# Giving clamped session items 128 copies of the last node's row, one for each partition

**Profiler page.** One profiled execution on the slowest core, in us unless ns is written; L12 is line 12 of the kernel. 1 busy time (PEld: TensorE's weight loads), 2 busy tenths in 40 slices (PEclk: granted clock), 3 DMA queues, 4 the chain that ended last, 5 costly groups with the idle time before them and its releaser, 6 DMA issues.

```text
span 11910.1 us, 127526 instructions
## 1 busy us (share of the span) xinstructions
PE 6493.5 (55%) x33706; PEld 5660.0 (48%) x33706; DVE 7822.0 (66%) x18015; ACT 1290.2 (11%) x1188; POOL 7657.7 (64%) x8024
## 2 busy tenths in 40 slices
PE   3012555556555555555455555555555555554667
PEld 3012555555555555555445555555555555552333
DVE  9999999988995555555555555555555555555433
ACT  2433222222220000000000000000000000003223
POOL 0002777777777777777667777777777777774342
PEclk9855777777777777777777777777777777776888
DMA  0000222222222222222322222222222222226887
GB/s 19 0 0 26 54 55 54 53 53 53 54 62 54 54 54 54 54 53 54 90 75 58 59 58 59 58 59 58 58 59 58 59 58 55 54 54 114 182 172 209
DMA packets 801633, 763.19 MB, mean 64 GB/s; under 512 B 520739, under 2 KB 634020, under 8 KB 801190
## 3 DMA queue, kind: packets, MB, share of 16 engines
q0 software_dynamic: 256512, 525.85, 20.0%
q1 hardware_dynamic: 543202, 229.23, 6.8%
q10 hardware_dynamic: 1732, 5.87, 0.1%
HBM read 562.34 MB, written 198.00 MB: 64 GB/s over the span
## 4 chain that ended last, share of the span: by engine, by line
POOL 39%; issue 20%; PE 15%; DMA 14%; DVE 10%; SPq 1%; ACT 1%; POOLq 0%; DVEq 0%; ACTq 0%
POOL room L538 39%; PE banks L639 12%; DMA room<-h_table,edges 5%; DMA room<-in_emb,edges 5%; DMA out_scores<-room 4%; PE banks L718 2%; DVE table L1136 2%; DVE table L1133 2%; DVE table L1167 1%; DVE table L1170 1%; DVE table L1155 1%; SPq L460 1%; DVE room L1406 1%; DVE room L1408 1%; PE banks L581 0%
## 5 line engine op out<-in xcount | busy, mean ns | idle before, releaser
L639 PE MATMUL banks<-room 128*128 128x128 f32 x30464 | 5526.0, 356 | 4164.2 <-DMA room<-h_table,edges 2089.6
L639 PEld LDWEIGHTS banks<-room 128*128 128x128 f32 x30464 | 5093.2, 261 | 4596.5 <-DMA room<-in_emb,edges 1995.4
L1259 DVE TENSOR_TENSOR table<-table,banks 128x256 f32 x7616 | 3138.4, 412 | 3377.7 <-PE banks L639 3350.9
L538 POOL DMA_INDIRECT room<-in_emb,edges x3808 | 3637.4, 955 | 2264.1 <-DMA tile_place<-tile_places 1103.9
L538 POOL DMA_INDIRECT room<-h_table,edges x3808 | 3620.8, 951 | 1234.8 <-issue 1045.8
L1234 DVE TENSOR_SCALAR room<-row_f,edges 128x256 f32<-128x256 f32 x7616 | 3160.4, 415 | 3.4 <-DMA tile_place<-tile_places 3.3
L561 POOL DMA_INDIRECT room<-g_table,room x400 | 398.3, 996 | 603.2 <-PE banks L700 408.6
L718 PE MATMUL banks<-table,room 128*128 (+1 forms) x1184 | 627.3, 683 | 275.8 <-ACT room L933 226.8
L896 ACT ACTIVATE room<-table 128x896 f32 (+1 forms) x42 | 39.8, 949 | 4791.4 <-DVE table L1259 4782.9
L718 PEld LDWEIGHTS banks<-table,room 128*128 128x128 f32 x1184 | 245.3, 217 | 616.4 <-issue 577.7
L602 PE MATMUL banks<-ident,table 128*128 128x128 f32 x208 | 48.3, 421 | 779.3 <-DVE table L1139 772.6
(11 more groups left out here) (182 smaller groups left out, 2770.6 us busy)
## 6 DMA issues: line engine op xcount, KB each, us to landing
out_scores<-room SPq DMA_DIRECT2D x288, 512.0 KB, 2.7
room<-in_emb,edges POOLq DMA_INDIRECT x3808
room<-h_table,edges POOLq DMA_INDIRECT x3808, 2.5
h_table<-table SPq DMA_DIRECT2D x1, 18816.0 KB, 67.9
room<-in_emb SPq DMA_DIRECT2D x98, 192.0 KB, 2.6
g_table<-table SPq DMA_DIRECT2D x1, 18816.0 KB, 67.9
edges<-sorted_edges SPq DMA_DIRECT2D x952, 12.0 KB
tile_place<-tile_places SPq DMA_DIRECT2D x952, 0.0 KB
```

Source lines behind the costliest of these rows:

```text
L538: pool.indirect_dma_start(rows[:, q % 4 * QUARTER + t, :], None, source, bass.IndirectOffsetOnAxis(edges[q // 2][:, at:at + 1], 0),).then_ ...
L639: last = pe.matmul(product_ps(q, t)[:, h * DIM:(h + 1) * DIM], places[:, (q % 2) * QUARTER + t, h * P:(h + 1) * P], rows[:, q % 4 * QUARTE ...
L1259: dve.tensor_tensor(into, into, product_ps(q, t), ALU.add).then_inc(folds[y] if t < QUARTER - 1 else folded[y][q % 4], 1)
```

**Old kernel.**

| what | value |
| --- | --- |
| median of three runs | 11939.9 us |
| profiled execution, time | 11911.91 us |
| profiled execution, span | 11910.1 us |
| scoring stage, first score tile to the end | 10951.65 to 11910.1 us |
| L561 (session gathers), 400 on Pool | 398.3 us busy, 996 ns each |
| L561, from issue to landing, min/median/max | 3.2/11.7/22.9 us |
| L538 (layer 2 gathers), from issue to landing, min/median/max | 2.4/2.5/2.7 us |
| ACT at L933 idle for a store of scores | 462.2 us, 66 times |
| DVE at L1436 idle for a store of scores | 394.1 us, 26 times |
| write of `g_table`, from issue to landing | 67.9 us |

**Computes.**

```python
# r_items: 50 columns of 1024 draws; 45 of them like the first two, 5 like the third
randint((1024,), 1636, 295180), randint((1024,), 472, 299964), ..., randint((1024,), 160, 37447), ...
...
g = _global_item_conv(item_emb, rows, cols, adj_values, LAYERS)    # 37501 x 128
hidden = g[items]                                                  # 1024 x 50 x 128
seq_hidden = jnp.take_along_axis(hidden, alias_inputs[:, :, None], axis=1)
sess = seq_hidden.sum(axis=1)
q = sess @ Wq.T + bq
k = seq_hidden @ Wk.T + bk
v = seq_hidden @ Wv.T + bv
att = jnp.einsum('bd,bld->bl', q, k) / jnp.sqrt(jnp.asarray(DIM, jnp.float32))
w = jax.nn.softmax(att, axis=-1)
sess_emb = jnp.einsum('bl,bld->bd', w, v)
select = W_K * _normalize(sess_emb)
g_norm = _normalize(g)
scores = select @ g_norm.T                                         # 1024 x 37501
```

**Change tried.** The final write of the table leaves out block 293, whose rows are beyond the last node. In its place 128 copies of row 37500 are written from SBUF. An item that is clamped to 37500 gets the index 37504 + its partition's number instead, by three more operations on VectorE between the two layers. Pool and ScalarE wait for both writes.

```diff
+LAST = N_NODES - 1
+COPIES_AT = (BLOCKS - 1) * P
+assert LAST < COPIES_AT
...
             sp.wait_ge(folded[1][3], TURNS)
-            sp.dma_start(g_v, table_b).then_inc(g_written, 16)
+            sp.dma_start(g_v[:, 0:BLOCKS - 1, :], table_b[:, 0:BLOCKS - 1, :]).then_inc(g_written, 16)
+
+            last_row = table_b[LAST % P:LAST % P + 1, LAST // P:LAST // P + 1, :]
+            sp.dma_start(g_table[COPIES_AT:COPIES_AT + P, :].rearrange("(o r) d -> o r d", o=1),
+                         last_row.to_broadcast([1, P, DIM])).then_inc(g_written, 16)
...
-                        pool.wait_ge(g_written, 16)
+                        pool.wait_ge(g_written, 32)
...
-            act.wait_ge(g_written, 16)
+            act.wait_ge(g_written, 32)
...
             done(dve.tensor_scalar(items_f, items_f, 0.0, float(N_NODES - 1), ALU.max, ALU.min))
+            done(dve.tensor_scalar(part_xf[:, 0:1], part_f[:, :], float(COPIES_AT - LAST), None, ALU.add))
+            done(dve.tensor_scalar(match, items_f, float(LAST), part_xf[:, 0:1], ALU.is_ge, ALU.mult))
+            done(dve.tensor_tensor(items_f, items_f, match, ALU.add))
```

**Predicted.** Stores waiting behind slow gathers set the scoring period; after the change Pool would. Saving about 259 us over seven periods and some 6 us on the first landing, less 3 to 5 us added, gave 11680 us, range 11645 to 11760.

**After the run.** The kernel now needs 2.5% less time.

The change takes 11638.74 us (median of four runs, 11635.48 to 11642.40) against 11940.84 us for the kernel before: a ratio of 0.9747, with an interval of 0.973 to 0.9764. On a second occasion it took 11633.67 us against 11917.02 us, a ratio of 0.9762 (0.9746 to 0.9779).

A forecast was written before the change was run, and what follows sets the result against it.

The forecast's parts named there:

- the repeated row: Scoring-stage gathers: about 79% read one table row, taken as why packets take 610 ns against 126 ns in layer 2.
- The way to the other side: Scoring-stage gathers: copies in 64 KB served as slowly as one row, near 610 ns, 11944 us; no chance of its own.
- the slow gathers: Scoring stage: a group's gathers hold 16 engines for 61 us, 13 us at 126 ns, and the stores wait.
- The store traffic: Scoring-stage queues: sharing with stores ruled out as cause, since store packets take 143 ns beside gathers, 144 ns without.
- a fixed price: Scoring-stage gathers: 610 ns per packet, used to give 61 us of engine time per group.
- The period: Scoring of session groups, closing sum to closing sum: from 126.6 us on average to 88 to 90 us.
- 31 us of attention: Scoring loop, from closing sum to Pool's next start: some 31 us, unchanged by the change.
- the first group's landing: Gathers of the first session group: some 6 us saved on their landing.
- The added work: The copies' store, the second wait and three small DVE operations: 3 to 5 us added.
- the saving of a period: Scoring stage: about 37 us saved in each of seven periods, 259 us in all.
- the likeliest case: Whole kernel: 11680 us after the change, with chance 0.94 of being faster.

**Why the forecast was right in its mechanism and short in its size.**

**The cause is the repeated row.** The change spreads the reads of one row over 128 copies. By the ranges of the item numbers about 79% of the gathered rows are the table's last row. Before, a gather packet took 610 ns in the scoring stage, with the copies 130 ns. With the whole change in place but one copy for all partitions the kernel took 11913.1 us, as the kernel before on that occasion (11909.0 us, ratio 1.0003), at 598 ns a packet. With no copies, but with 128 distinct rows of the table standing in for the last row, it took 11629.1 us, at 125 ns. Two neighbouring copies gave 11652.6 us, at 216 ns. So neither the extra write nor the place nor the order of the copies brings the gain. The way to the other side, that 128 copies in one stretch of 64 KB would be served as slowly as one row, did not come about, and the two-copy run shows how far off it was.

These packet times are means over two kinds. In the traces' records of single packets half of a gather's 32 packets carry 4096 bytes, eight rows, and half carry 4 bytes and take 9 ns; the large ones took 1212 ns before (11000 to 11800 us) and 252 ns after (10960 to 11500 us), while store packets of 4096 bytes took 161 and 162 ns.

**How it reached the end.** The prediction said that the slow gathers hold the 16 DMA engines for 61 us a group and that the stores of scores wait for it. The trace of the kernel before, 11210 to 11280 us, in the middle of a group's gathers, shows the engines full (packets, MB, share):

```profile
q0 software_dynamic: 1332, 2.72, 77.7%
q1 hardware_dynamic: 1610, 5.64, 19.8%
```

Together they take 97.5%, and 1332 gather packets in 70 us are 19 per us where Pool issues 25.6. The backlog grows until gathers land 22.9 us after issue; stores issued beside them land as late or later (24.0 us beside 21.7 us in one stretch, 20.2 us beside 14.2 us in another); ScalarE and VectorE sat idle for stores for 462.2 and 394.1 us, and the closing sum of the next group, which VectorE reaches only after six turns of scores (18 tiles, six of them its own), came at 11289.3 us though its gathers had been issued by 11243 us. After the change a gather lands in 3.0 us (median) and the sum starts 3.7 us after the fortieth gather is issued; before, it started 47.2 us after.

**The store traffic is not the cause of slow packets.** The prediction took this from store packets of 143 ns beside the gathers and 144 ns without. With the repeated row kept and stores cut to an eighth of their bytes, gather packets still took 637 ns under backlog and the kernel 11783.6 us. The first group's gathers, before any store of scores was issued, show it without stores. Kernel before, 10834 to 10880 and 10890 to 10905 us, and kernel after, 10890 to 10905 us:

```profile
q0 software_dynamic: 940, 1.94, 29.7%
...
q0 software_dynamic: 330, 0.69, 100.3%
...
q0 software_dynamic: 384, 0.79, 20.1%
```

While Pool's gathers brought 20.4 packets per us (940 in 46 us), a packet took 233 ns. At Pool's full 25.6 per us the engines fell behind with nothing beside the gathers: they got through 22 per us, 729 ns each, where the kernel after takes 126 ns. So the 610 ns are not a fixed price, as the prediction had them, though that was near enough for its sum; with the engines full, the quotient says no more than that 16 engines get through 19 to 22 packets per us. Stores do lengthen the backlog: the longest landing of a gather was 22.9 us beside whole stores, 15.8 us beside stores of an eighth of the bytes.

**The period.** From one group's closing sum to the next took 126.6 us before; the forecast was 88 to 90 us, made up of 52 us of Pool's issue, 5 us of landing and 31 us of attention until Pool starts again. Measured: 87.2 us on average; in one group 50.6, 3.6 and 33.6 us, 87.9 together, so the sum of the terms was right. The forecast of the first group's landing was right too: its last gather landed in 2.5 us in place of 8.2 us. But Pool issued that gather 2.5 us later, and the closing sum came only 3.2 us earlier, where 6 us were forecast. The added work was to cost 3 to 5 us: Pool's wait for the writes of the table grew by 2.3 us, from 75.4 to 77.7 us, which these two traces hide, as the gathers of layer 2 ended as much earlier (the first session gather starts at 10834.4 us, before at 10834.5 us). The stretch after the last sum is 2.7 us longer. Trace against trace the saving is 886.2 - 610.4 = 275.8 us in the seven periods, plus 3.2, less 2.7: 276.4 us. Forecast were 259 + 6 - 4, about 260. The first step that failed is thus the saving of a period: 37 us were taken, by the upper end of 88 to 90 us, and 39.4 us came, 17 us over seven periods (the first of them took 83.3 us, the others 86.8 to 88.5).

**The base.** The larger step that failed was to take a saving worked out in the profiled execution of before (11911.9 us) off the median of other runs (11939.9 us), 28 us longer. Medians on the first occasion differ by 302.1 us, the profiled executions by 276.4 us. Taken off the profiled execution itself, the same saving would have given 11911.9 - 260 = 11652 us, 13 us from the 11638.7 measured and not 41. On two later occasions the kernel before took 11909.0 and 11917.0 us, and on the second of them the change took 11633.7 us: it is the time of before that moves most. The range, with 35 us below the likeliest case, left no room for the period and the base together; either alone would have stayed inside it. What moves the kernel before from occasion to occasion was not found.

**How the engines order the two queues is not settled.** The Trainium skill, "DMA: Bandwidth & Descriptors", section "Queues, rings and completion order", says that each DMA engine takes turns between its queues, one packet each. By that rule a store of 16 packets, one for each engine, would wait for about one gather packet, an estimate of 1.2 us from the records above. The trace does not agree: with stores of only 16 packets the kernel took 11757.6 us, and such stores landed 7.0 and 9.1 us after issue, beside gathers at 6.8 and 8.1 us, but 1.9 us after issue once the gathers were done. The same section says that a completion signal lands only after every earlier write of that engine, on any queue. That is not what held these stores, as their data was late: of three issued from 11165.3 us on, no data packet began before 11168.2 us, and the last began at 11172.7 us. Whether the packets waited in the engines' queues or came to them late, no run here tells.

**What to carry to other kernels.**

Before blaming an indirect DMA's size, work out its time per packet (share x 16 x window / packets) and compare it with another gather in the same trace: a factor of five between them pointed straight at the indices, here clamped to one row. Compare gathers only with gathers, as the quotient is a mean over large and very small packets; where the engines are full, set packets per us against the rate of issue. Here a few copies of such a row sufficed (two gave a ratio of 0.9781, 128 of them 0.9747 to 0.9762), and what was gained showed up in other transfers that had stood behind the gathers. When a saving is read from a profile whose execution differs from the median, put the difference into the range.

**What was not expected.**

- With one repeated row the engines got through 19 gather packets per us beside whole stores, 20.5 beside stores of an eighth of the bytes and 22 with no store of scores, where Pool issues 25.6. That small shortfall was enough for gathers to land up to 22.9 us after issue.
- Small stores, too, wait behind that backlog: the longest landing of a store fell from 28.8 us only to 18.3 us with an eighth of the bytes, and to 14.2 us with an eighth of the packets. Cutting stores to an eighth of their bytes took off 125 us (11783.6 against 11909.0 us) and the same bytes in an eighth of the packets 159 us (11757.6 against 11917.0 us), while the change, with whole stores, took off 283 us on that last occasion.
- TensorE's granted clock averaged 0.80 of full speed over the overlapped scoring of before (10951 to 11759 us) and 0.93 after (10951 to 11515 us), a mixture of its two levels of 1.2 and 2.4 GHz, with the engine busy 67% and 85% of the time. The mean matmul of the scores, over the whole stage, went from 683 to 611 ns. The clock was higher where TensorE waited less. We read it as a consequence and not a cause of the gain, since Pool's issue and the attention set the period after the change; no run holds the clock apart.
